# A four-layer graph network on one core: counts stored in fifths, input and second weight loaded in pieces inside the counting stage

## The chip, the cores and the metric

The kernel runs on one core of one Trainium2 chip. The metric is the device time of one execution in microseconds (us); the median of several executions is compared. All of the work below is on this one core's engines: TensorE (PE), VectorE (DVE), ScalarE (ACT), GpSimd (POOL), and SyncE (SP), which here only issues DMAs.

## The reference

1,250 nodes with 512 features, 20,000 edges sorted by destination, four layers, each as `x = layernorm(x + layer(x))`. Layers 0 and 1 are attention over the edges, layer 2 a degree-normalised aggregation, layer 3 four transformer blocks whose attention is masked by the edges. Every layer uses the edges only through how often a pair (source, destination) occurs. Cut to what matters for the first layer:

```python
s = HW @ a[:512]; t = HW @ a[512:]
e = leaky_relu(s[row] + t[col], 0.2)
m = segment_max(e, row); ex = exp(e - m[row])
att = ex / segment_sum(ex, row)[row]
agg = segment_sum(att[:, None] * h[col], row)      # 1250 x 512
```

## The kernel before

The kernel turns the edge list into a dense 1250 x 1250 matrix of counts and then works densely. The **counting stage** makes that matrix in 50 windows of 25 destinations, two windows to a *pair* (`PAIRS` is 25), all under fixed loops written out in program order on each engine:

- DVE builds one-hot rows for each chunk of 125 edges (`one_hot`, two instructions on L991 and L992). A window has three fixed chunks and at least one more in a loop whose length comes from a table. Every tenth window (0, 10, 20, 30, 40) DVE and PE each load 30 values of that table into registers with one instruction.
- PE multiplies the one-hots (L1473, in the loop L1490) into a bank of `psA`, three banks in turn, and runs two small warm-up products (L1476) after each fixed one.
- After a pair, ACT copies the bank to `ct[p % 3]` in SBUF (`copy_counts`, L628). Its copy for pair p first waits until the store of `ct` of pair p - 3 has landed: `act.wait_ge(ct_out[p % R], 32 * (p // R))`, with `R = 3`.
- After pair p, PE does the items of `items_after(p)`: the transposes of pair p - 1 (item "b", L1467), and after pairs 3, 6 and 9 a product for a row of scores (item "t", L1460). They alternate between the banks `psC` and `psD`. PE starts item q only when ACT has taken item q - 2 (`pe.wait_ge(item_taken, q - 1)`). ACT takes a "b" item with a copy into `cb` (L648) and a logarithm (L650), a "t" item with two copies (L640, L641). `cb` has two halves of PT; group g of five pairs uses half g % 2.
- SP stores, in this order for each p: `ct` of pair p to `count_t_dram` (two DMAs, 112 and 13 rows, L417 and L418), and behind pairs 6, 11, 16, 21 and 26 a whole group of `cb` to `count_dram` (two DMAs of 1,094 and 127 KB). From the third group on, ACT waits for the store of the group two back before it writes `cb`: `act.wait_ge(cb_out[g % 2], 32 * (g // 2))`.

Ahead of these stores SP's queue issues, in program order: the edges, `XT` (the transposed input, 2,500 KB, L403), fourteen small constants (L408), then `X` (2,500 KB, L409), three broadcasts (`bv_all`, `bias3`, `angle`, L410 to L412), a wait for `u_ready` (PE's first small products), and the second layer's weight `W_gatT` (1,024 KB, L414). Only then comes the store of pair 0.

After the counting stage DVE makes the first layer's scores, ACT their exponentials, PE turns them (L1503) and multiplies them with `X` (L1524). PE needs `W_gatT` just before (L1531, behind `layer_w_in`), and `X` for the first product (behind `x_in`). SP, after the last counts, waits for all their stores (`ct_out`, `cb_out`) and then issues the first spline weight (L439) and the mask stores.

Of the kernel before, what the change touches and what calls it, by code (L numbers as in the profile page):

```python
# [25 lines left out]
TP = 125  # L26
T = N // TP
FC = F // 128
# [7 lines left out]
PAIRS = WINDOWS // 2  # L36
# [55 lines left out]
def program(nc, a, out):  # L92

    ctx = ExitStack()
    with ctx:
# [11 lines left out]
        count_dram = scratch("count_dram", (T, TP, N))  # L107
# [6 lines left out]
        X = sb("X", [128, T, F])  # L114
# [4 lines left out]
        PT = MP[:, T * N:T * N + 2 * T * GW + R * N]  # L119
# [15 lines left out]
        wslot = [WS[:, FC * F * i:FC * F * (i + 1)].rearrange("p (c f) -> p c f", c=FC) for i in range(3)]  # L135
# [4 lines left out]
        def column(n):  # L140
# [106 lines left out]
        const_in, edges_in, rows_in, window_in, ident_in, x_in, xt_in = (  # L247
            sem(n) for n in ("const_in", "edges_in", "rows_in", "window_in", "ident_in", "x_in", "xt_in"))
# [25 lines left out]
        eye1, inv_ready, inv_taken, layer_w_in = (sem(n) for n in ("eye1", "inv_ready", "inv_taken", "layer_w_in"))  # L274
# [124 lines left out]
        def _(sp):  # L399
# [4 lines left out]
            for name, to in (("head_of", head_of[:, :, :]), ("minus_centre", centre),  # L404
# [1 line left out]
                             ("bq", q_bias), ("bk", bk), ("bm1", bm1), ("freqs", freq[0:64, :]),  # L406
                             ("f_b1", fb1[64:80, :]), ("f_b2", fb2), ("f_w1", fw[0:64, 0:16]), ("f_w2", fw[64:80, :])):
                sp.dma_start(to, a[name]).then_inc(const_in, 16)  # L408
            sp.dma_start(X[0:TP, :, :], a["x"].rearrange("(t p) f -> p t f", p=TP)).then_inc(x_in, 16)  # L409
            sp.dma_start(bv_all[0:TP, :], a["b_skip"].partition_broadcast(TP)).then_inc(bias_in, 16)  # L410
            sp.dma_start(bias3[0:TP, :], a["L2_b"].partition_broadcast(TP)).then_inc(bias_in, 16)
            sp.dma_start(angle, a["noise"].partition_broadcast(64)).then_inc(bias_in, 16)  # L412
            sp.wait_ge(u_ready, 1)
            sp.dma_start(wslot[2], a["W_gatT"].rearrange("(c p) f -> p c f", p=128)).then_inc(layer_w_in, 16)  # L414

            def rows_out(to, source, s):
                sp.dma_start(to[0:112], source[0:112]).then_inc(s, 16)  # L417
                sp.dma_start(to[112:TP], source[112:TP]).then_inc(s, 16)  # L418

            for p in range(PAIRS + 2):  # L420
                if p < PAIRS:
                    sp.wait_ge(ct_copied, p + 1)
                    rows_out(count_t_dram[p], ct[p % R], ct_out[p % R])
                if p == max(ROW_AT) + 1:
                    sp.wait_ge(item_taken, p + 2)
                    sp.dma_start(rows_dram[0:1, :], t_row[127:128, :]).then_inc(s_in, 16)
                if p == max(ROW_AT) + 2:
                    sp.wait_ge(s_in, 16)
                    sp.dma_start(s08[0:TP, :], rows_dram[0].rearrange("(t p) -> p t", p=TP), allow_slow_non_contiguous=True).then_inc(s_in, 16)
                if p >= 6 and p % 5 == 1:  # L430
                    g = p // 5 - 1
                    sp.wait_ge(cb_copied, 5 * (g + 1))
                    rows_out(count_dram[:, :, 2 * TP * g:2 * TP * (g + 1)].rearrange("j p c -> p j c"),
                             PT[:, 1500 + 2500 * (g % 2):4000 + 2500 * (g % 2)].rearrange("p (j c) -> p j c", j=T), cb_out[g % 2])
            for i in range(R):
                sp.wait_ge(ct_out[i], 32 * len(range(i, PAIRS, R)))
            for i in range(2):
                sp.wait_ge(cb_out[i], 32 * len(range(i, 5, 2)))
            sp.dma_start(pslot[0], a["spline_w"][0]).then_inc(w_in[0], 16)  # L439
            for t in range(T):  # L440
                sp.wait_ge(mask_ready, t + 1)
# [3 lines left out]
            for t in range(T):  # L445
                for k in range(TP // DW):
                    p, half = divmod(t * (TP // DW) + k, 2)
# [107 lines left out]
            for b in range(BLOCKS):  # L555
# [8 lines left out]
                for h in range(HEADS):  # L564
                    n = b * HEADS + h
                    for t in range(T):
# [4 lines left out]
                        what, p = piece_of(h, t - 1) if t else (None, 0)  # L571
# [6 lines left out]
                        i = T * n + t + 3  # L578
# [17 lines left out]
            for t in range(T):  # L596
                sp.wait_ge(x_normed, t + 1)
                sp.dma_start(outs[t][0:112], X[0:112, t, :]).then_inc(out_done, 16)
                sp.dma_start(outs[t][112:TP], X[112:TP, t, :]).then_inc(out_done, 16)
            sp.wait_ge(x_in, 16)  # L600
            sp.wait_ge(out_done, 2 * 16 * T)

        @block.gpsimd
# [15 lines left out]
        def _(act):  # L619
# [12 lines left out]
            def take_item(what):  # L632

                q = item[0]
                item[0] += 1
                bank = acc[q % 2]
                act.wait_ge(item_ready, q + 1)
                if what[0] == "t":
                    c0, w0 = COLS[what[1]]
                    act.activation(t_row[:, c0:c0 + w0], bank[:, 0:w0], ACT.Copy)  # L640
                    act.activation(t_row02[0:TP, c0:c0 + w0], bank[0:TP, 0:w0], ACT.Copy, scale=SLOPE).then_inc(item_taken, 1)  # L641
                else:
                    p = what[1]
                    g, k = divmod(p, 5)
                    blocks = bank[0:TP, 0:2 * QW].rearrange("p (h r c) -> p h r c", h=2, r=PARTS)
                    if g >= 2 and k == 0:
                        act.wait_ge(cb_out[g % 2], 32 * (g // 2))
                    act.activation(cb[g % 2][0:TP, :, :, 2 * DW * k:2 * DW * (k + 1)], blocks, ACT.Copy).then_inc(cb_copied, 1)  # L648
                    logs = log_c[0:TP, :, 2 * DW * p:2 * DW * (p + 1)].rearrange("p (r h) c -> p h r c", h=2)
                    act.activation(logs, blocks, ACT.Ln, bias=tiny[0:TP, :], scale=1.5).then_inc(item_taken, 1)  # L650
# [19 lines left out]
            def place0(t):  # L670
                act.wait_ge(turned, t + 1)
                g = min(g for g in range(len(GROUPS0)) if t < GROUPS0[g][1])
                at = TP * (t - GROUPS0[g][0])
                if t == GROUPS0[3][0]:
                    for i in range(R):
                        act.wait_ge(ct_out[i], 32 * len(range(i, PAIRS, R)))
                    for i in range(2):
                        act.wait_ge(cb_out[i], 32 * len(range(i, 5, 2)))
                act.activation(pt0[g][0:TP, :, at:at + TP], blocks_B[0:TP, :, 0:TP], ACT.Copy).then_inc(placed, 1)

            def take0(k):
# [28 lines left out]
            for n in range(1, 2 * NB):  # L710
                h, k = divmod(n, NB)
# [32 lines left out]
                if n in MASK_T_AT:  # L744
                    j = MASK_T_AT[n]
# [680 lines left out]
        def _(pe):  # L1426
# [97 lines left out]
                    mm = pe.matmul(acc[k % 2][:, 0:TP * (t1 - t0)], X[0:TP, j, 128 * c:128 * (c + 1)], pt0[g][0:TP, j, :], start=(j == 0), stop=(j == T - 1))  # L1524
                mm.then_inc(acc_ready, 1)

            pe.wait_ge(layer_w_in, 16)
            pe.wait_ge(att_done, 8)
            for f in range(FC):
                for o in range(FC):  # L1530
                    mm = pe.matmul(psA[:, 16 * f:16 * (f + 1)], wslot[2][:, o, 128 * f:128 * (f + 1)], att16[:, o, :], start=(o == 0), stop=(o == FC - 1))  # L1531
            mm.then_inc(u_ready, 1)
            pe.wait_ge(x_in, 16)
            turn_p(0)
            for k in range(A1):
                multiply0(k)
# [43 lines left out]
            for n in range(2 * NB):  # L1580
                h, k = divmod(n, NB)
# [42 lines left out]
                pe.wait_ge(xt_placed, t - 1)  # L1624
                turn_x1(t, turn_hi[t % 2])

            pe.wait_ge(layer_w_in, 16 * (1 + FC))
            turn_late(7)
            score_nodes(1)
            turn_late(8)  # L1630
# [43 lines left out]
            def fill(q):  # L1674
                what, k = fill_of(q)
                if what == "h":
                    if k >= 2:
                        pe.wait_ge(h_copied, 3 + k - 1)
                    else:
                        pe.wait_ge(s0_copied, len(BATCHES))  # L1680
                    for place in range(2):
                        g, t = H_PIECES[2 * k + place]
                        mm = project_h(bank_A[k % 2], place, g, t)
                    mm.then_inc(h_ready, 1)
                if what == "cond":
                    pe.wait_ge(h_copied, H_UNITS)
                    pe.wait_ge(cond_part_done, 1 + k)
                    at, w = COND_COLS[k]
                    for c in range(0, w, BANK):
                        n = min(BANK, w - c)  # L1690
                        for row in (0, 32, 64, 96):
                            mm = pe.matmul(psA[row:row + 32, c:c + n], fw[64:80, :], cond_h[:, at + c:at + c + n], start=True, stop=True)
                    mm.then_inc(cond_part_ready, 1)
                if what == "skip":
                    t, part = divmod(k, 2)
                    if k == 0:
                        pe.wait_ge(layer_w_in, 16 * (1 + 2 * FC))
                        pe.wait_ge(cond_part_done, 3)
                    if part == 0:
                        at_least(pe, skip_added, t - 1)  # L1700
                    for f in (2 * part, 2 * part + 1):
                        mm = pe.matmul(bank_A[t % 2][0:TP, :], tile_of(XT, f, t), skip_chunk[f], start=(f == 0), stop=(f == FC - 1))
                    if part:
                        mm.then_inc(skip_ready, 1)
# [28 lines left out]
            def project_h2(t):  # L1733
                pe.wait_ge(xt_placed, T + t + 1)
                if t == 0:
                    pe.wait_ge(layer_w_in, 16 * (1 + 3 * FC))
                    pe.wait_ge(acc_taken, A1 + N1 // 2)
                at_least(pe, h2_step, t - 1)
                for f in range(FC):
                    mm = pe.matmul(acc[t % 2][0:TP, :], tile_of(XT, f, t), skip_chunk[f], start=(f == 0), stop=(f == FC - 1))  # L1740
                mm.then_inc(h2_ready, 1)
# [243 lines left out]
```

## Time and profile before

| | us |
|---|---|
| median of 3 executions (lowest, highest) | 2738.66 (2734.43, 2740.51) |
| the profiled execution, its own time | 2740.45 |
| its span in the trace | 2738.6 |
| PE busy | 2600.5 (95%) |
| DVE busy | 1556.2 (57%) |
| ACT busy | 1111.2 (41%) |
| mean granted clock of PE | 0.978 of full |

The counting stage takes the first 160 us or so. Times of rows are us from the span's start. The profile's own time is 1.85 us over its span, and 1.8 us over the median.

### The profile page before, as it was taken

The page shows a single profiled execution, that of the slowest core. Times are in us where ns is not written, and L with a number is a line of the kernel's source. Part 1 is how long each engine was busy: PE and PEld are TensorE (multiplying, and loading weights), DVE is VectorE, ACT ScalarE, POOL GpSimd, SP SyncE. Part 2 cuts the span into 40 slices and gives each one's busy share as a digit, 9 for nine tenths or more (in the row PEclk, how much of TensorE's full clock was granted, in tenths as well). Part 3 has the DMA queues.
Part 4 walks back from the last instruction along what each step waited for, and adds up shares of the span by engine and source line. Part 5 has one row for each costly group of instructions (what it writes and reads, how often), then busy time and mean ns, then how long its engine had stood idle before and what let it go on. Part 6 is the DMA issues. An engine that isn't in the chain of part 4 may idle for free.

```text
span 2738.6 us, 38466 instructions
## 1 busy us (share of the span) xinstructions
PE 2600.5 (95%) x15124; PEld 1601.5 (58%) x15124; DVE 1556.2 (57%) x2662; ACT 1111.2 (41%) x1492; POOL 113.2 (4%) x96
## 2 busy tenths in 40 slices
PE   5789999999999799999999999999999999999998
PEld 4575444458877445666644566644666644566654
DVE  4683857619999544545435655345655455544553
ACT  2343644418988512544312544311544311544411
POOL 0000000010000001000011000010100010100010
PEclk8989999999999899999999999999999999999999
DMA  4343211201112213667302766402765502656702
GB/s 147 104 147 111 77 61 62 79 2 54 56 38 74 65 36 84 157 140 175 82 33 69 170 140 167 90 18 68 168 138 141 136 18 58 153 134 140 166 1 75
DMA packets 183504, 262.58 MB, mean 96 GB/s; under 512 B 16791, under 2 KB 135149, under 8 KB 180896
## 3 DMA queue, kind: packets, MB, share of 16 engines
q1 hardware_dynamic: 182509, 259.01, 36.5%
q8 instruction: 121, 1.98, 0.3%
q10 hardware_dynamic: 816, 1.12, 0.1%
q14 instruction: 58, 0.48, 0.1%
HBM read 225.63 MB, written 34.44 MB: 95 GB/s over the span
## 4 chain that ended last, share of the span: by engine, by line
PE 86%; DVE 4%; issue 4%; ACT 3%; SPq 2%; DMA 2%; DVEq 0%; ACTq 0%
PE psA L1818 12%; PE psC L1835 7%; PE psB L1862 7%; PE psB L1855 5%; PE psB L1835 5%; PE psD L1791 5%; PE psC L1791 5%; PE psB L1602 3%; PE psA L1602 3%; PE psC L1929 2%; PE psB L1650 2%; PE psD L1929 2%; PE psC L1602 2%; PE psD L1602 2%; PE psC L1524 2%
## 5 line engine op out<-in xcount | busy, mean ns | idle before, releaser
L886 ACT ACTIVATE MP<-MP,cols 125x1250 f32<-125x1250 f32 x160 | 214.0, 1338 | 440.9 <-DVE cols L1326 440.9
L1835 PE MATMUL psC<-MP 32*128 32x320 f32 (+1 forms) x1280 | 370.2, 438 | 6.6 <-DVE MP L1338 6.6
L1835 PE MATMUL psD<-MP 32*128 32x320 f32 (+1 forms) x1280 | 370.2, 438 | 0.0
L1835 PE MATMUL psB<-MP 32*128 32x290 f32 (+3 forms) x2560 | 370.2, 427 | 0.0
L1835 PEld LDWEIGHTS psB<-MP 32*128 32x128 f32 (+1 forms) x2560 | 292.0, 186 | 11.9 <-issue 0.3
L1338 DVE STREAM_TRANSPOSE MP<-MP 128x1280 f32<-128x1280 f32 x160 | 241.4, 1509 | 60.8 <-PE psB L1835 60.8
L1326 DVE CUSTOM_DVE_ANT_0 MP<-psA,OT 125x1250 f32<-125x1250 f32 x107 | 156.2, 1460 | 191.2 <-PE psA L1818 182.6
L1835 PEld LDWEIGHTS psC<-MP 32*128 32x128 f32 (+1 forms) x1280 | 233.3, 187 | 53.4 <-issue 20.7
L891 ACT ACTIVATE MP<-MP,cols 125x1250 f32<-125x1250 f32 x160 | 214.0, 1338 | 90.1 <-DVE cols L1331 90.1
L1835 PEld LDWEIGHTS psD<-MP 32*128 32x128 f32 (+1 forms) x1280 | 233.3, 187 | 0.0
L1862 PE MATMUL psB<-XT,WS 128*128 128x512 f32 (+1 forms) x576 | 216.3, 518 | 4.0 <-ACT MP L881 4.0
L1818 PE MATMUL psA<-MP 128*125 128x512 f32 (+1 forms) x480 | 190.3, 532 | 10.8 <-DVE cols L1326 10.6
L1818 PE MATMUL psA<-QK 128*125 128x512 f32 (+1 forms) x480 | 184.0, 518 | 4.9 <-DVE cols L1326 2.6
L616 POOL TENSOR_TENSOR X<-X,bias 125x512 f32<-125x512 f32 x80 | 100.2, 1270 | 1949.3 <-DVE MP L1290 1227.6
L1855 PEld LDWEIGHTS psB<-WS,XT 128*128 128x128 f32 (+1 forms) x1280 | 149.8, 189 | 12.6 <-issue 12.3
L1862 PEld LDWEIGHTS psB<-XT,WS 128*128 128x128 f32 x576 | 105.9, 189 | 86.7 <-issue 79.7
L1855 PE MATMUL psB<-WS,XT 128*128 128x128 f32 (+1 forms) x1280 | 155.8, 277 | 0.0
L1818 PEld LDWEIGHTS psA<-MP 128*125 128x125 f32 x480 | 87.2, 192 | 111.3 <-issue 96.7
L865 ACT ACTIVATE cols<-moments,eps 125x1 f32<-125x1 f32 x90 | 26.5, 295 | 309.1 <-DVE moments L1273 309.1
L1791 PE MATMUL psC<-WS,OT 128*125 128x512 f32 x320 | 144.6, 594 | 4.1 <-DVE OT L1359 4.1
L1818 PEld LDWEIGHTS psA<-QK 128*125 128x125 f32 x480 | 86.2, 187 | 105.5 <-issue 96.9
L1791 PE MATMUL psD<-WS,OT 128*125 128x512 f32 x320 | 143.9, 592 | 0.0
(331 smaller groups left out, 4337.6 us busy)
## 6 DMA issues: line engine op xcount, KB each, us to landing
OT<-mask_dram SPq DMA_DIRECT2D x107, 546.9 KB
MP<-mask_dram SPq DMA_DIRECT2D x53, 546.9 KB
MP<-value_dram SPq DMA_DIRECT2D x192, 128.0 KB, 4.5
MP<-in_spline_w SPq DMA_DIRECT2D x18, 1024.0 KB, 4.9
MP<-value_dram SPq DMA_DIRECT2D x64, 256.0 KB, 7.5
WS<-in_m_w SPq DMA_DIRECT2D x8, 1024.0 KB, 10.9
OT<-mask_dram SPq DMA_DIRECT2D x107, 63.5 KB
value_dram<-VH SPq DMA_DIRECT2D x48, 128.0 KB, 3.1
```

Of the source, the lines that this page charges most:

```text
L616: pool.tensor_tensor(X[0:TP, t, :], X[0:TP, t, :], bias3[0:TP, :], ALU.add).then_inc(bias3_added, 1)
L886: act.activation(p, p, ACT.Exp, bias=own(shift2, i), scale=-1.0, accum_out=own(den2, i)).then_inc(exped, 1)
L891: act.activation(p, p, ACT.Copy, scale=own(inv2, i)).then_inc(prob_ready, 1)
L1326: dve.tensor_tensor_reduce(strip_p[i % 2][0:TP, 0:N], psA[0:TP, 0:N], mask_slot[i % 3][0:TP, :], -1.0, NO_ROW, ALU.add, ALU.min, own(shift ...
L1338: dve.transpose(turned_at(n, t), strip_p[i % 2].rearrange("p (c x) -> p c x", x=128)).then_inc(turned, 1)
L1602: mm = pe.matmul(bank, basis[n % 3][:, c, TP * i:TP * (i + 1)], pslot[n % 3][:, c, :], start=(k == 0 and c == 0), stop=(k == NB - 1 and c ...
L1791: mm = pe.matmul(acc[t % 2][0:TP, :], tile_of(OT, f, t), w[:, f, :], start=(f == 0), stop=(f == FC - 1))
L1818: mm = pe.matmul(psA[0:TP, c0:c0 + w0], q[:, TP * t:TP * (t + 1)], k[:, c0:c0 + w0], start=True, stop=True)
L1835: mm = pe.matmul(strip_ps[a_][:, 0:T * w], values4[32 * a_:32 * a_ + rows, block, :], p_t[32 * a_:32 * a_ + rows, :, c, 32 * k:32 * k + w] ...
L1855: mm = pe.matmul(piece_ps[0:nodes.stop - nodes.start, DH * k:DH * (k + 1)], XT[:, f, nodes], wslot[2][:, f, DH * h:DH * (h + 1)], start=(f ...
L1862: mm = pe.matmul(piece_ps[:, 0:w0], wslot[s][:, f, DH * (h + 1):DH * (h + 2)], XT[:, f, c0:c0 + w0], start=(f == 0), stop=(f == FC - 1))
L1929: mm = pe.matmul(acc[k % 2][:, 0:w0], wslot[1][:, f, 128 * o:128 * (o + 1)], XT[:, f, c0:c0 + w0], start=(f == 0), stop=(f == FC - 1))
```

## The change

Six edits, all in the order and size of SP's DMAs; no instruction of PE, DVE or ACT is added or taken away.

1. `X` is no longer loaded in one DMA ahead of the counts, but as ten DMAs of 125 rows x 512 (250 KB), one behind each of pairs 10 to 19. The waits on `x_in` count 160 in place of 16.
2. `W_gatT` is no longer loaded in one DMA there either, but as four of 256 KB behind pairs 2 to 5. The waits on `layer_w_in` count accordingly.
3. The three broadcasts and the wait for `u_ready` stay ahead of the counts.
4. A group of `cb` is stored in five parts of two tiles each, two DMAs for each part, behind pairs 5g + 6 to 5g + 10; the last four parts follow behind the loop. The descriptors' shape (1,000-byte rows) is the same as before.
5. ACT's wait before it writes `cb` again is now for all ten DMAs of the group two back (160 in place of 32).
6. Behind a pair, the order on SP is: the store of `ct`, the two DMAs for the row of scores (pairs 10 and 11), a piece of `W_gatT` or `X`, a fifth of `cb`.

```diff
-            sp.dma_start(X[0:TP, :, :], a["x"].rearrange("(t p) f -> p t f", p=TP)).then_inc(x_in, 16)
             sp.dma_start(bv_all[0:TP, :], ...)
             sp.dma_start(bias3[0:TP, :], ...)
             sp.dma_start(angle, ...)
             sp.wait_ge(u_ready, 1)
-            sp.dma_start(wslot[2], a["W_gatT"].rearrange("(c p) f -> p c f", p=128)).then_inc(layer_w_in, 16)
...
+            def counts_out(g, part):
+                if part == 0:
+                    sp.wait_ge(cb_copied, 5 * (g + 1))
+                source = PT[:, 1500 + 2500 * (g % 2):4000 + 2500 * (g % 2)].rearrange("p (j c) -> p j c", j=T)
+                tiles = slice(2 * part, 2 * part + 2)
+                rows_out(count_dram[tiles, :, 2 * TP * g:2 * TP * (g + 1)].rearrange("j p c -> p j c"), source[:, tiles, :], cb_out[g % 2])
...
-                if p >= 6 and p % 5 == 1:
-                    g = p // 5 - 1
-                    sp.wait_ge(cb_copied, 5 * (g + 1))
-                    rows_out(count_dram[:, :, 2 * TP * g:2 * TP * (g + 1)]..., cb_out[g % 2])
+                if p in (2, 3, 4, 5):
+                    f = p - 2
+                    sp.dma_start(wslot[2][:, f, :], a["W_gatT"][128 * f:128 * (f + 1), :]).then_inc(layer_w_in, 16)
+                if 10 <= p < 10 + T:
+                    t = p - 10
+                    sp.dma_start(X[0:TP, t, :], a["x"][TP * t:TP * (t + 1), :]).then_inc(x_in, 16)
+                if p >= 6:
+                    counts_out(*divmod(p - 6, 5))
+            for k in range(PAIRS - 4, PAIRS):
+                counts_out(*divmod(k, 5))
...
-                        act.wait_ge(cb_out[g % 2], 32 * (g // 2))
+                        act.wait_ge(cb_out[g % 2], 160 * (g // 2))
```

## Rows read from the trace of the kernel before

**Rows 1.** Busy time by stretch: us, each engine's busy us, PEclk, DMA share, GB/s.

```profile
0.00:185.00 185.00, 127.74 (x795) 95.42 (x796) 119.80 (x483) 59.83 (x104) 0.75 (x6) 0.86 0.44 134
185.00:2738.60 2553.60, 2472.80 (x14332) 1506.08 (x14330) 1436.42 (x2180) 1051.36 (x1388) 112.41 (x90) 0.99 0.37 93
```

**Rows 2.** Waits of the first 185 us: total, times, longest.

```profile
ACT MP L628 <- PE psA L1473: 68.2, 23, 11.4
...
ACT MP L628 <- DMA count_t_dram<-MP: 18.6, 1, 18.6
...
PE psC L1467 <- ACT QK L641: 10.4, 1, 10.4
```

**Rows 3.** Timeline of SP, 14 to 40 us: start, duration, engine, line, operation.

```profile
14.34 0.33 SPq L409 DMA_DIRECT2D X<-in_x  x1
14.71 14.20 SPq L410 DMA_DIRECT2D bv_all<-in_b_skip  x1
...
34.42 2.93 SPq L417 DMA_DIRECT2D count_t_dram<-MP  x1
```

**Rows 4.** Timeline of ACT, 23 to 54 us (idle before, releaser in brackets).

```profile
23.08 0.59 ACT L628 ACTIVATE MP<-psA 125x500 f32<-125x500 f32 x1 [2.32 <-PE psA L1473]
...
50.22 0.59 ACT L628 ACTIVATE MP<-psA 125x500 f32<-125x500 f32 x1 [18.61 <-DMA count_t_dram<-MP]
...
51.18 0.61 ACT L641 ACTIVATE QK<-psC 125x512 f32<-125x512 f32 x1
```

**Rows 5.** Timeline of PE around windows 10 and 30.

```profile
35.80 2.74 PE L1460 MATMUL psC<-XT,WS 128*128 128x512 f32 x6
...
41.07 0.38 PE L1476 MATMUL psB<-ones_f 128*128 128x256 bf16 x2
51.84 1.20 PE L1467 MATMUL psC<-ident_sb,MP 125*125 125x125 f32 x4 [10.39 <-ACT QK L641]
59.92 0.46 PE L1473 MATMUL psA<-OT 125*125 125x250 bf16 x1 [6.87 <-issue]
...
114.25 0.47 PE L1473 MATMUL psA<-OT 125*125 125x250 bf16 x1 [7.08 <-DVE OT L992]
```

**Rows 6.** Timeline of DVE at windows 10, 20 and 30.

```profile
48.70 0.29 DVE L991 TENSOR_SCALAR OT<-VH,WS 125x250 bf16<-125x250 int16 x1 [7.84 <-issue]
...
85.81 0.29 DVE L991 TENSOR_SCALAR OT<-VH,WS 125x250 bf16<-125x250 int16 x1 [2.42 <-issue]
...
113.74 0.29 DVE L991 TENSOR_SCALAR OT<-VH,WS 125x250 bf16<-125x250 int16 x1 [7.61 <-issue]
```

**Rows 7.** Busy time by stretch again, for transfers and clock.

```profile
24.00:34.00 10.00, 8.66 (x61) 5.88 (x59) 8.27 (x39) 4.88 (x7) 0.00 (x0) 1.00 0.33 129
...
60.00:65.60 5.60, 4.91 (x21) 3.48 (x22) 4.19 (x19) 0.17 (x1) 0.00 (x0) 0.50 0.00 0
...
149.00:155.00 6.00, 5.29 (x38) 3.23 (x36) 5.30 (x26) 1.74 (x3) 0.00 (x0) 1.00 0.81 229
```

**Rows 8.** Timeline of SP at pair 10.

```profile
92.35 0.30 SPq L417 DMA_DIRECT2D count_t_dram<-MP  x1
...
93.14 0.26 SPq L426 DMA_DIRECT2D rows_dram<-QK  x1
```

**Rows 9.** Waits of SP's own queue, first 180 us.

```profile
SPq L438 <- DMA count_dram<-MP: 5.4, 1, 5.4
```

**Rows 10.** Timeline of ACT and PE at the first group's reuse.

```profile
95.97 0.59 ACT L648 ACTIVATE MP<-psD 125x500 f32<-125x500 f32 x1
...
99.31 0.59 ACT L628 ACTIVATE MP<-psA 125x500 f32<-125x500 f32 x1 [2.18 <-PE psA L1473]
...
102.95 0.60 PE L1467 MATMUL psD<-ident_sb,MP 125*125 125x125 f32 x4
```

**Rows 11.** DMA issues by line: KB each, median us to landing.

```profile
WS<-in_edge_rows SPq DMA_DIRECT2D x1, 78.1 KB, 2.3
```

**Rows 12.** The chain of work that ended last, 165 to 200 us.

```profile
174.35 4.34 PE psC L1524 x20
178.70 2.23 PE psD L1524 x20
```

More of the change, by code:

```diff
@@ L429, in _ @@
                     sp.dma_start(s08[0:TP, :], rows_dram[0].rearrange("(t p) -> p t", p=TP), allow_slow_non_contiguous=True).then_inc(s_in, 16)
-                if p >= 6 and p % 5 == 1:
-                    g = p // 5 - 1
-                    sp.wait_ge(cb_copied, 5 * (g + 1))
-                    rows_out(count_dram[:, :, 2 * TP * g:2 * TP * (g + 1)].rearrange("j p c -> p j c"),
-                             PT[:, 1500 + 2500 * (g % 2):4000 + 2500 * (g % 2)].rearrange("p (j c) -> p j c", j=T), cb_out[g % 2])
+                if p in (2, 3, 4, 5):
[8 more added lines that the diff above has]
+                counts_out(*divmod(k, 5))
             for i in range(R):
@@ L437, in _ @@
             for i in range(2):
-                sp.wait_ge(cb_out[i], 32 * len(range(i, 5, 2)))
+                sp.wait_ge(cb_out[i], 160 * len(range(i, 5, 2)))
             sp.dma_start(pslot[0], a["spline_w"][0]).then_inc(w_in[0], 16)
@@ L599, in _ @@
                 sp.dma_start(outs[t][112:TP], X[112:TP, t, :]).then_inc(out_done, 16)
-            sp.wait_ge(x_in, 16)
+            sp.wait_ge(x_in, 16 * T)
             sp.wait_ge(out_done, 2 * 16 * T)
@@ L677, in place0 @@
                     for i in range(2):
-                        act.wait_ge(cb_out[i], 32 * len(range(i, 5, 2)))
+                        act.wait_ge(cb_out[i], 160 * len(range(i, 5, 2)))
                 act.activation(pt0[g][0:TP, :, at:at + TP], blocks_B[0:TP, :, 0:TP], ACT.Copy).then_inc(placed, 1)
@@ L1525, in multiply0 @@
                 mm.then_inc(acc_ready, 1)
-            pe.wait_ge(layer_w_in, 16)
+            pe.wait_ge(layer_w_in, 16 * FC)
             pe.wait_ge(att_done, 8)
@@ L1532, in _ @@
             mm.then_inc(u_ready, 1)
-            pe.wait_ge(x_in, 16)
+            pe.wait_ge(x_in, 16 * T)
             turn_p(0)
@@ L1625, in turn_late @@
                 turn_x1(t, turn_hi[t % 2])
-            pe.wait_ge(layer_w_in, 16 * (1 + FC))
+            pe.wait_ge(layer_w_in, 16 * 2 * FC)
             turn_late(7)
@@ L1696, in fill @@
                     if k == 0:
-                        pe.wait_ge(layer_w_in, 16 * (1 + 2 * FC))
+                        pe.wait_ge(layer_w_in, 16 * 3 * FC)
                         pe.wait_ge(cond_part_done, 3)
@@ L1735, in project_h2 @@
                 if t == 0:
-                    pe.wait_ge(layer_w_in, 16 * (1 + 3 * FC))
+                    pe.wait_ge(layer_w_in, 16 * 4 * FC)
                     pe.wait_ge(acc_taken, A1 + N1 // 2)
```

## The prediction

> **What bounds the kernel now.** I read the busy time by stretch first. After 185 us PE is busy for 2472.8 of 2553.6 us, while it is busy for only 127.7 of the first 185 us [rows 1]. So whatever delays the start of that long PE stretch is paid in full, and the change lies wholly in the stretch before it. Next come the waits there [rows 2]. ACT's 68.2 us for PE are 23 short pauses of an engine with little to do. The one large wait for a transfer is ACT's copy of a pair on the landing of a count store, 18.6 us, once. Beside it stands a single wait of PE, 10.4 us, on ACT's copy of the score row. The timelines show that these are one event.
>
> SP issues `X` at 14.34. The next DMA, 125 rows for `bv_all`, occupies SP for 14.20 us, to 28.91; the rest of that preamble lasts until the first count store at 34.42 [rows 3]. That store's source was ready at 23.08 + 0.59 = 23.67, when ACT ended the copy of pair 0 [rows 4]. It has landed by the time ACT can copy pair 3, at 50.22, which waits for it: 18.61 us [rows 4]. PE did the score product of pair 3 until 35.80 + 2.74 = 38.54 and the heads of pair 4 until 41.07 + 0.38 = 41.45; its next item needs the bank that ACT has not yet emptied, and PE stands still until 51.84, 10.39 us [rows 5]. After that item PE loads its table values, and the first product of window 10 starts at 59.92 [rows 5]. DVE has loaded its own table by then: its first one-hot of window 10 is at 48.70, after 7.84 us in which it waited for nothing that the profile shows [rows 6]. In the same stretch the transfers were one 125-row load: a DMA share of 0.33 at 129 GB/s from 24 to 34 us, clock 1.00 [rows 7]. The 2,500 KB of `X` at that rate take 2,560 KB / 129 GB/s = 19.8 us, which fits 14.34 to about 34.
>
> **Part 1: `X` and `W_gatT` leave the head of SP's queue.** SP comes to the first store once the small preamble is issued and u_ready has come; the first copy of pair 0 ended at 23.67, so the store is issued then in place of 34.42. How soon must it land to cost nothing? I take ACT's work from the rows: the copy of pair 3, 0.59, then the score row's two copies, which ended 51.79 - 50.81 = 0.98 us after it [rows 4]. PE wants the bank at 41.45, so the store must be there by 41.45 - 0.98 - 0.59 = 39.9. The isolated landing is short; the other bound is the store before, 34.42 to 50.2, which is 15.8 us behind all that was queued [rows 3, 4]. Even that from 23.67 gives 39.5. I take the wait of PE as wholly gone: **-10.4 us**. ACT's other 8.2 of the 18.6 us lie beside PE and DVE work and bring nothing.
>
> What is late next: PE's item starts at 41.45, and the first product of window 10 comes 59.92 - 51.84 = 8.08 us later, at 49.53 [rows 5]. DVE's first one-hots come at 48.70 and are 0.45 us long with both instructions, at most 49.2 [rows 6]. So DVE is just ahead of PE, and no part of the 10.4 is lost to it; but nothing more can be won either, since DVE's own table load stood beside the wait. That load is 7.84 us at window 10, 2.42 at 20 and 7.61 at 30 [rows 6]. It doesn't follow the traffic: at window 30 it is as long as at window 10, with `X` long in place. So I leave it at 7.8. Were it the traffic's doing and fell to 2.4, both engines would gain 5.4 us more. I keep that as the lower end.
>
> The clock: before, PE is granted 0.50, the lower of its two levels (1.2 GHz), from 60.0 to 65.6, and works 4.91 us of it [rows 7]. After, the idle time is that of the loads alone, about 7 us as at window 30 [rows 5], where PE also pauses. I expect the same slow pair behind it, so 0. The bound: the first 20 products of the long stretch took 4.34 us where the next 20, of the same count, took 2.23 [rows 12]. One such group of work falling to the other level moves the time by 2.1 us either way; I allow two, 4.2.
>
> **Part 2: the pieces behind the pairs.** `W_gatT`: four DMAs of 256 KB behind pairs 2 to 5, needed only after the last pair: 0. `X`: ten pieces of 250 KB. At 129 GB/s [rows 7] each takes 2.0 us. A store of `ct`, 244 KB, and a fifth of a group, also 244 KB, at the 229 GB/s of a stretch that stores counts [rows 7] take 1.1 us each. Together 4.2 us of a pair's 3.6 (99.31 to 102.95 [rows 10]) if nothing overlaps, so over pairs 10 to 14 the queue could grow by 3.0 us; a `ct` store has three pairs, about 10.9 us, to land, and then come the 7 idle us at window 30 [rows 5]. SP issues five DMAs for a pair, at 0.30 and 0.40 us [rows 8] some 1.8 us of its 3.6. `X` is complete behind pair 19, some 30 us ahead of the product that reads it at 174.35 [rows 12]. Cost 0.
>
> **Part 3: groups in fifths.** What ACT waits for moves closer. Before, group 0 left behind pair 6 and was needed behind pair 11. Now its last fifth leaves behind pair 10, after the `ct` store (92.35), the row DMA (93.14) and a piece of `X` [rows 8], so by 94.5, and ACT wants it at 95.97 [rows 10]. From its issue it needs, for the piece ahead of it, 2.0, its own 1.1 and a landing of about 2.3 (what 78 KB alone took [rows 11]), 5.4 in all: 99.9. ACT then waits some 3.9 us. Is that paid? The item is 0.48 + 0.67 = 1.15 us long [rows 10], and the copy of pair 12, due at 99.31, slips by 1.7. But PE wants this bank only for the item behind pair 13, at 102.95 [rows 10]: with 1.15 for the item and 0.59 for that copy there are 1.3 us in hand. Nothing reaches PE: 0. The upper bound is a landing that takes as long as the whole last group's, 5.4 us [rows 9], plus the 2.0 of the piece: 101.9, which exposes 0.7 us. At pairs 15 and 20 the same wait has a longer pair behind it (or no piece of `X`), so at most 0.7 each, **0 to 2.1 us**; I take 0.
>
> A rule speaks against this edit. The wait of SP for the whole last group was 5.4 us for 1.22 MB [rows 9], and 78 KB took 2.3 [rows 11]. The Trainium skill (DMA: Bandwidth & Descriptors, "Anatomy of one DMA" and "Bandwidth") gives every DMA a fixed part of about 2.0 us and advises batches of 1 MiB and more; the small load's 2.3 us agrees. By an estimate from that page, five small stores in place of one pay four fixed parts more, 8 us for a group if they came one after another, and if ACT sat out one such group the time would be 2736.3 in place of 2728.3; they are issued without waiting for each other, a pair apart, so by it too only the last one's landing counts.
>
> **Part 4: the end of the stage.** Behind the last pair SP now issues ten DMAs of fifths in place of two, some 8 x 0.35 = 2.8 us more, and with them wait the first spline weight and the mask stores. None of these is read before the long PE stretch is under way: 0; bound 2.8.
>
> **Sum.** 2740.45 (own time of the profiled execution; span 2738.6) - 10.4 + 0 + 0 + 0 = 2730.05. That execution is 1.8 us above the median of 2738.66; from the median the same sum is **2728.3 us**, a gain of 0.38%. About 0.2%, 5.5 us, is what a measurement of this kernel can tell from no change.
>
> **Rivals.**
>
> *A. The wait moves to the reuse of `cb` (slower).* Five engines' worth of `X` piece ahead of each fifth delays the last one, at pairs 10, 15 and 20. It speaks for it that the fifth has 1.5 us where the group had five pairs. Free until it lands 6.7 us after 94.5. To end 5.5 us above today it must give back 10.4 and 5.5 over three places, 5.3 us each, so each last fifth would need 12.0 us from issue to landing. The store behind the big loads took 15.8 [rows 3, 4], so such times exist; but 1.1 us of fifth, 2.0 us of piece and 2.3 us of landing don't make it. Time then: 2744.2 or more. Chance 0.04.
>
> *B. SP's queue stays blocked (within 0.2%).* The 14.20 us at L410 could be the work of `XT`, issued at the same queue before `X`, and not of `X`; then the first store still leaves late. Each microsecond that it lands after 39.9 costs one. With half the stall left, 2733.5; with all, 2738.7. Against it stand the rows: the traffic from 24 to 34 us is at the rate of one 125-row load, and only `X` is that long [rows 7]. Chance 0.08.
>
> *C. The gain is there and partly given back (within 0.2%)*: two or more groups of products at the lower clock, 4.2 us, and the bounds of parts 3 and 4, 2.1 and 2.8. Together they leave 1.3 of 10.4: up to 2737.4. Chance 0.10.
>
> *D. The table load shrinks too*: -10.4 - 5.4, 2722.9. Chance 0.06; faster.
>
> **Chances and range.** The forecast holds 0.72. Faster is the forecast and D, with 0.02 of the nearer part of C: 0.80. Within is most of B and C: 0.16. Slower 0.04. The range goes down to D and the 2.9 us by which the clock may help it, 2720, and up to a gain of 3.7 us, with the clock's 4.2 and the bound of 2.1 against it, 2735. Left out are A and the worse halves of B and C, under 0.2 in all.
>
> **What would show it.** Right: the first store of `count_t_dram` at about 23.7 us; no wait of ACT L628 on a transfer; no wait of PE L1467 on ACT near 41 us; PE's first product of window 10 near 49.5; the first of the long run of L1524 near 174.35 - 10.4 = 164.0; L991's pauses of 7.8 and 7.6 us unchanged; short waits of ACT L648 on `count_dram`, with no wait of PE behind them. Wrong: SP still standing at L410 for many microseconds; PE waiting for ACT behind pair 13 or 17; L991's first long pause at 2.4; the stretch after the start of L1524 longer than the 2738.6 - 174.35 = 2564.3 us of before by more than 4 us.

## The result, and the profile after

| | before | changed |
|---|---|---|
| median of 20 executions, us | 2734.32 | 2725.99 |
| lowest, highest | 2724.91, 2747.94 | 2719.40, 2737.01 |
| span of the profiled execution | 2738.6 | 2718.1 |
| PE's first long run of products with `X` starts at | 174.35 [rows 12] | 167.48 |
| from there to the end of the span | 2564.3 | 2550.6 |

The ratio is 0.9971, 95% interval 0.9959 to 0.9984: 7.9 us faster, between 4.4 and 11.2. Timed again beside experiments 9 and 11 the same kernel came to 0.9983 (0.9965 to 1.0001), an interval that just reaches no change. The predicted 2728.3 lies 2.3 us over the median.

The spans differ by 20.5 us, and most of that is not the change. The stretch from the start of those products to the end has the same instructions in both kernels, and its length in thirteen profiled executions, those of both kernels and of all experiments below, ran from 2550.6 to 2569.8 us, mean 2560.4. The changed kernel's profile is the shortest of them, and a second profile of the very same program is the longest. So the start of that stretch, not the span, is the measure of the counting stage.

Busy time by stretch, changed kernel (columns as in [rows 1]; the cut is put at 175 us, some 10 us earlier, as the stretch moved):

```profile
0.00:175.00 175.00, 124.62 (x768) 92.13 (x769) 116.77 (x479) 56.98 (x100) 0.75 (x6) 0.87 0.46 139
175.00:2718.10 2543.10, 2468.26 (x14358) 1505.18 (x14357) 1439.57 (x2183) 1055.16 (x1392) 112.51 (x90) 0.99 0.37 94
```

The waits of its first 185 us, against [rows 2]:

```profile
ACT MP L638 <- PE psA L1483: 68.9, 22, 14.0
...
ACT MP L658 <- DMA count_dram<-MP: 9.0, 3, 4.5
ACT QK L650 <- PE psC L1470: 7.3, 3, 3.1
```

The 18.6 us of ACT for a `count_t_dram` store are gone, and so are the 10.4 us of PE for ACT's copy. New is a wait of the "b" item's copy for `count_dram`, three times, 9.0 us. (On ACT, PE and DVE, L638 is L628 of before, and so on: ten lines on.) The timelines of SP, against [rows 3] and [rows 8]:

```profile
14.80 0.32 SPq L409 DMA_DIRECT2D bv_all<-in_b_skip  x1
...
15.55 0.47 SPq L411 DMA_DIRECT2D condT<-in_noise  x1
23.46 0.33 SPq L415 DMA_DIRECT2D count_t_dram<-MP  x1
...
82.29 0.35 SPq L415 DMA_DIRECT2D count_dram<-MP  x1
...
85.30 0.30 SPq L434 DMA_DIRECT2D cols<-rows_dram  x1
85.64 4.40 SPq L440 DMA_DIRECT2D X<-in_x  x1
```

The broadcasts take 0.32 to 0.47 us each in place of 14.20, and the first count store leaves at 23.46 in place of 34.42. PE, at the places of [rows 5]:

```profile
40.98 0.60 PE L1477 MATMUL psC<-ident_sb,MP 125*125 125x125 f32 x4
48.66 0.46 PE L1483 MATMUL psA<-OT 125*125 125x250 bf16 x1 [7.08 <-DVE OT L1002]
...
105.39 0.47 PE L1483 MATMUL psA<-OT 125*125 125x250 bf16 x1 [9.64 <-DVE OT L1002]
```

And the chain of work that ended last, where [rows 12] has 174.35:

```profile
167.48 4.20 PE psC L1534 x20
```

PE's item that began at 51.84 begins at 40.98, and window 10 starts at 48.66 in place of 59.92: 11.3 us earlier. At window 30 its pause has grown from 7.08 to 9.64 us. DVE shows the same, at windows 10, 20, 30 and 40, against [rows 6]:

```profile
47.75 0.29 DVE L1001 TENSOR_SCALAR OT<-VH,WS 125x250 bf16<-125x250 int16 x1 [7.20 <-issue]
...
74.68 0.29 DVE L1001 TENSOR_SCALAR OT<-VH,WS 125x250 bf16<-125x250 int16 x1 [2.41 <-issue]
...
104.88 0.29 DVE L1001 TENSOR_SCALAR OT<-VH,WS 125x250 bf16<-125x250 int16 x1 [10.16 <-issue]
...
131.71 0.29 DVE L1001 TENSOR_SCALAR OT<-VH,WS 125x250 bf16<-125x250 int16 x1 [3.93 <-issue]
```

These are the loads of the table values. At window 30: 10.16 us, before 7.61; at window 40: 3.93, where the kernel before has 2.40 (its row, at 138.35 us). ACT at the first reuse of the count buffer, against [rows 10]:

```profile
83.89 0.59 ACT L638 ACTIVATE MP<-psA 125x500 f32<-125x500 f32 x1 [1.81 <-PE psA L1483]
88.96 0.59 ACT L658 ACTIVATE MP<-psD 125x500 f32<-125x500 f32 x1 [4.49 <-DMA count_dram<-MP]
...
90.01 0.59 ACT L638 ACTIVATE MP<-psA 125x500 f32<-125x500 f32 x1
```

The last fifth, issued by 83.1, let ACT go on at 88.96. ACT lost 4.49 us and had caught up by the time PE needed the bank: PE's item behind pair 13 starts at 91.53, and the 11.24 us between ACT's copies of pairs 11 and 14 are the same in both kernels.

**Where the stage's 6.9 us come from.** Copies of a pair by ACT, before less changed: pair 2, 29.80 - 29.49 = 0.3; pair 5, 65.43 - 54.16 = 11.3; pair 14, 106.55 - 95.13 = 11.4; pair 15, 119.77 - 110.90 = 8.9; pair 16, 8.2; pair 19, 8.2; pair 20, 143.09 - 136.45 = 6.6; pair 24, 6.9. So 11.0 are won in one step at pairs 3 to 5, 2.5 are lost at the load of window 30, 0.7 behind it, 1.5 at the load of window 40. Another 0.2 come back behind window 40. The 0.7 lie beside a lower clock: PE stands longer at window 30, and the granted clock is 0.50, the lower level (1.2 GHz), for 2.1 us of pair 16, where before it was back at 1.00 half a microsecond into it.

### The profile page after: what moved, and what is told of

Same layout as the page of the kernel before. It is cut to its first block, busy times and chain, and to the rows that moved or that the text cites. A ratio compares the mean times of both kernels' runs of the same rounds, so it can differ in the third digit from the quotient of the medians.

```text
span 2718.1 us, 38519 instructions
## 1 busy us (share of the span) xinstructions
PE 2592.9 (95%) x15124; PEld 1597.3 (59%) x15124; DVE 1556.3 (57%) x2662; ACT 1112.1 (41%) x1492; POOL 113.3 (4%) x96
## 4 chain that ended last, share of the span: by engine, by line
PE 87%; DVE 4%; issue 4%; ACT 3%; DMA 1%; DVEq 0%; SPq 0%; ACTq 0%
PE psA L1828 12%; PE psC L1845 7%; PE psB L1872 7%; PE psB L1865 5%; PE psB L1845 5%; PE psD L1801 5%; PE psC L1801 5%; PE psB L1612 3%; PE psA L1612 3%; PE psC L1939 3%; PE psB L1660 2%; PE psD L1939 2%; PE psC L1612 2%; PE psD L1612 2%; PE psC L1534 2%
## 5 line engine op out<-in xcount | busy, mean ns | idle before, releaser
L1828 PE MATMUL psA<-MP 128*125 128x512 f32 (+1 forms) x480 | 184.4, 519 | 4.9 <-DVE cols L1336 4.6
```

Of the source, the lines that this page charges most:

```text
L1828: mm = pe.matmul(psA[0:TP, c0:c0 + w0], q[:, TP * t:TP * (t + 1)], k[:, c0:c0 + w0], start=True, stop=True)
```

## The experiments

All but the last three are one profiled execution each, judged by the start of the first long run of products (before 174.35, one profile; changed 167.48; the same changed kernel in a second profile 168.64, so about 1 us is noise) and by the pauses of DVE at the table loads. The second number says more, as it repeats closely where little is in flight: 7.20 to 7.26 us at window 10 in the six profiles with the table unmoved and the input in pieces, 2.40 to 2.42 at window 20. With much in flight it repeats less well. The two profiles of the changed kernel have 10.16 and 10.14 us at window 30, but 3.93 and 3.52 at window 40, and the two of the padded table (experiments 8 and 11) have 4.60 and 5.27 at window 30. So 8.55 can't be told from 8.75 below, nor 9.89 from 10.16, while 7.6 and 10.2 are far apart.

**1. Whole groups again.**

```diff
-                if p >= 6:
-                    counts_out(*divmod(p - 6, 5))
-            for k in range(PAIRS - 4, PAIRS):
-                counts_out(*divmod(k, 5))
+                if p >= 6 and p % 5 == 1:
+                    group_out(p // 5 - 1)
```

`group_out` stores a whole group in two DMAs, and the waits on `cb_out` count 32 for each group again.

> The changed kernel, but each group of counts is stored whole as before; input and weight stay in pieces. Judged by the start of the first long run of products with the input (174.35 us before, 167.48 in the changed kernel) and by the table loads of DVE and PE at window 30 (7.1 and 7.6 us before, 9.7 and 10.0 changed). Theory X (the ten input pieces lengthen the table loads): still 9.5 to 10 us at window 30, start near 167.5. Rival F (the fifths do it): 7.1 to 7.6 us at window 30, start near 164 to 165. Both: no wait of ACT for a landing at the reuse of the count buffer, as the group has five pairs again; if that wait cost PE anything, the start is earlier by it.

Start 165.97. DVE's pauses at windows 30 and 40:

```profile
104.70 0.29 DVE L997 TENSOR_SCALAR OT<-VH,WS 125x250 bf16<-125x250 int16 x1 [9.89 <-issue]
...
129.59 0.29 DVE L997 TENSOR_SCALAR OT<-VH,WS 125x250 bf16<-125x250 int16 x1 [2.40 <-issue]
```

9.89 at window 30 with no fifth anywhere: with the input pieces in the queue the load is long, fifths or not. Whether the pieces do it themselves, or by holding up the group's store (issued at 89.26, 5.2 us before this load; in the kernel before at 97.40, 8.4 us before it), is not separated. Window 40 is back at 2.40. ACT waits for no store of counts at all. PE's start is 1.5 us earlier, no more than the loads at windows 40 and 30 are shorter (1.53 and 0.27); so ACT's 9.0 us of waits in the changed kernel cost PE nothing that can be seen here.

**2. The fifths alone** (input and weight at the head, as before the change).

> Only the fifths; input and second weight are loaded at the head of SP's queue as before. The stall theory: ACT waits 18 to 19 us for the first count store again, and the run of products starts at 173.5 to 175. Theory X: table loads at window 30 as before, 7.1 to 7.6 us. Rival F: 9.5 us or more there, start at 176 or later.

Start 177.36, 3.0 us later than the kernel before. The waits of its first 180 us:

```profile
ACT MP L635 <- DMA count_t_dram<-MP: 18.5, 1, 18.5
...
PE psC L1474 <- ACT QK L648: 10.3, 1, 10.3
```

DVE's pauses at windows 30 and 40:

```profile
114.79 0.29 DVE L998 TENSOR_SCALAR OT<-VH,WS 125x250 bf16<-125x250 int16 x1 [8.55 <-issue]
...
140.23 0.29 DVE L998 TENSOR_SCALAR OT<-VH,WS 125x250 bf16<-125x250 int16 x1 [2.40 <-issue]
```

The stall is back in full, so the fifths have no part in the gain. The start is 2.4 us past the expected band, and the load at window 30 is 8.55: neither theory's number. With the fifths alone it is 0.9 us longer than before; with the input pieces in the queue, by experiment 1, 2.3 us. Of the 3.0 us by which the products start later, ACT's copies place about 1 at this load and the other 1.9 in pairs 16, 20 and 21, beside a lower clock: from 120 to 124 us it is 0.56, in the kernel before 0.97.

**3. The weight at the head, input in pieces.**

```diff
             sp.wait_ge(u_ready, 1)
+            for f in range(FC):
+                sp.dma_start(wslot[2][:, f, :], a["W_gatT"][128 * f:128 * (f + 1), :]).then_inc(layer_w_in, 16)
...
-                if p in (2, 3, 4, 5):
-                    f = p - 2
-                    sp.dma_start(wslot[2][:, f, :], a["W_gatT"][128 * f:128 * (f + 1), :]).then_inc(layer_w_in, 16)
```

> The changed kernel with the second layer's weight (1,024 KB) loaded ahead of the counts, input in pieces as changed. The stall theory, by which the input's 125-row load alone blocks the queue: no wait of ACT for a count store before pair 10, start of the products at 167 to 168. Rival: the weight takes part in the stall; then ACT waits some us at pair 3 and the start is later by up to that wait.

No wait of ACT for a count store before pair 10: the weight alone makes no stall. DVE's pauses at windows 30 and 40 are 10.31 and 3.58 us, as in the changed kernel. The start, 169.51, is 1.5 us over the expected band. It was lost ahead of window 10: the table load begins at 41.4 us, in the changed kernel's first profile at 40.2 and in its second at 42.2. Busy time from 34 to 38 us, for this kernel and the changed kernel's first profile:

```profile
34.00:38.00 4.00, 4.00 (x11) 1.93 (x10) 2.00 (x10) 0.59 (x1) 0.00 (x0) 0.62 0.20 63
```

```profile
34.00:38.00 4.00, 4.00 (x14) 2.00 (x15) 2.37 (x12) 0.59 (x1) 0.00 (x0) 1.00 0.36 100
```

PE is busy for all 4 us in both, at a mean clock of 0.62 here and of 1.00 there; the second profile of the changed kernel has 0.57. So the late starts of these two profiles go with a lower clock in pairs 3 and 4, which one and the same program shows in one execution and not in the other.

**4. The input at the head, the weight in pieces.**

> The changed kernel with the input loaded in one DMA ahead of the counts, weight in pieces. The stall theory: SP stands about 14 us at the DMA behind it again, the first count store leaves near 33 us; without the weight's 1,024 KB between them it lands some us sooner than before, near 42 to 47, so the start of the products is at 168 to 173 with table loads of 7.1 to 7.6 us at window 30 (theory X). If the input were not the blocker, the start would be near 164.

SP's timeline:

```profile
14.12 0.32 SPq L409 DMA_DIRECT2D X<-in_x  x1
14.48 14.09 SPq L410 DMA_DIRECT2D bv_all<-in_b_skip  x1
```

The waits of its first 180 us:

```profile
ACT MP L636 <- DMA count_t_dram<-MP: 14.8, 1, 14.8
...
PE psC L1475 <- ACT QK L649: 6.6, 1, 6.6
```

The input's one DMA alone makes SP stand 14.09 us and brings the stall back: 6.6 us of PE in place of 10.4, with the weight's 1,024 KB no longer in front of the first store. Start 172.08. Of the 10.4 us of PE's wait, then, all hang on the input's place, and 3.8 of them only while the weight is there as well. The load at window 30 is 8.69, over the 7.1 to 7.6 expected and close to experiment 2's 8.55: the fifths are in both. Not tried was the input at the head as 112 and 13 rows, so it stays open how much of the 14 us is its size and how much its shape. `XT`, as large and in 128 rows, stands at the head in every version, and the longest that SP stood behind it in the changed kernel was 3.95 us.

**5. Each input piece as 112 and 13 rows.**

```diff
-                    sp.dma_start(X[0:TP, t, :], a["x"][TP * t:TP * (t + 1), :]).then_inc(x_in, 16)
+                    sp.dma_start(X[0:112, t, :], a["x"][TP * t:TP * t + 112, :]).then_inc(x_in, 16)
+                    sp.dma_start(X[112:TP, t, :], a["x"][TP * t + 112:TP * (t + 1), :]).then_inc(x_in, 16)
```

> The changed kernel, each input piece of 125 rows split into 112 and 13 rows as the count stores are. The 125-row piece ran at a DMA share of 0.33. If that is what makes the pieces queue up: share well above 0.33 while pieces move, the transfers done before the load at window 30 is over, ACT's waits of 4.5 and 3.9 us at the reuse of the count buffer fall under 3. Theory X in its form 'transfers in flight lengthen the load': load at window 30 between 7.5 and 9 us, start of the products at 165 to 167. If the number of DMAs counts and not their length in time: no change, 167.5.

Busy time during the load of window 30, this kernel:

```profile
97.00:99.00 2.00, 0.00 (x0) 0.00 (x0) 0.00 (x0) 0.08 (x1) 0.00 (x0) 0.85 0.81 238
99.00:101.00 2.00, 0.00 (x0) 0.00 (x0) 0.00 (x0) 0.00 (x0) 0.00 (x0) 0.50 0.44 143
101.00:103.00 2.00, 0.00 (x0) 0.00 (x0) 0.00 (x0) 0.00 (x0) 0.00 (x0) 0.50 0.00 0
```

And of the changed kernel:

```profile
103.00:105.00 2.00, 0.00 (x0) 0.00 (x0) 0.12 (x1) 0.00 (x0) 0.00 (x0) 0.50 0.32 120
```

Nothing moves any more from 101 us on, where pieces of the changed kernel still run at a share of 0.32 at 103 to 105. Start 166.06 and ACT's longest wait of 2.5 us are as expected; the pause at window 30, 9.30, is over the 7.5 to 9 expected, though nothing moved in its last 3 us. A share of 0.33, as a 125-row DMA shows alone [rows 7], is close to 5 of 16 engines (0.31). The Trainium skill (DMA: Bandwidth & Descriptors, "Why a DMA increments its semaphore by 16 and not by 1") gives a DMA the largest number of engines up to 16 that divides the slowest dimension of both its sides, which is 5 for 125 rows and 16 for 112. The 0.33 agrees with the 5; the 0.81 at 97 to 99 us holds stores as well, so the 16 is not seen by itself.

**6. Input pieces away from the loads** (pairs 6 to 8, 16 to 18, 21 to 24).

> The changed kernel with the ten input pieces behind pairs 6 to 8, 16 to 18 and 21 to 24, so that none is in flight at the table loads of windows 20, 30 and 40. Theory X: 7.1 to 7.6 us at window 30 and 2.3 to 2.9 at window 40 again, start of the products 3.5 to 4.5 us earlier than the changed kernel's, 163 to 164. Rival F: loads as in the changed kernel, start near 167.5.

DVE's pauses at windows 20, 30 and 40:

```profile
75.80 0.29 DVE L1001 TENSOR_SCALAR OT<-VH,WS 125x250 bf16<-125x250 int16 x1 [3.55 <-issue]
...
104.01 0.29 DVE L1001 TENSOR_SCALAR OT<-VH,WS 125x250 bf16<-125x250 int16 x1 [8.75 <-issue]
...
130.69 0.29 DVE L1001 TENSOR_SCALAR OT<-VH,WS 125x250 bf16<-125x250 int16 x1 [3.76 <-issue]
```

Start 166.46: only 1.0 of the 3.5 to 4.5 us came, no more than noise. Window 30 falls from 10.16 to 8.75, the level of the fifths alone (experiment 2 has 8.55), and window 20 now pays: 3.55 in place of 2.41. A piece spared at one load was met at another. "The input pieces do it" was too narrow. Busy time over the load of window 30, in the order of what was moved, for the kernel before, this one, and the changed kernel:

```profile
105.80:113.50 7.70, 1.33 (x10) 1.01 (x10) 0.34 (x2) 1.74 (x3) 0.00 (x0) 0.77 0.20 62
```

```profile
94.90:103.60 8.70, 1.34 (x10) 1.02 (x10) 0.36 (x3) 1.75 (x3) 0.00 (x0) 0.70 0.30 89
```

```profile
94.30:104.60 10.30, 1.33 (x10) 1.01 (x10) 0.41 (x3) 1.75 (x3) 0.00 (x0) 0.75 0.57 192
```

Pause at window 30 against the rate in its stretch: 7.61 us at 62 GB/s (before), 8.55 at 90 (experiment 2), 8.75 at 89, 9.30 at 141 (experiment 5), 9.89 at 176 (experiment 1), 10.16 at 192.

At other windows the rate does not set it. This kernel at window 20, then experiment 1 at window 40:

```profile
71.90:75.00 3.10, 2.86 (x18) 2.53 (x18) 0.35 (x2) 1.18 (x4) 0.00 (x0) 1.00 0.51 161
```

```profile
126.80:129.50 2.70, 1.34 (x10) 1.02 (x10) 0.39 (x3) 1.74 (x3) 0.00 (x0) 0.88 0.45 159
```

The rates are alike, and both have a piece of the input and a store of `ct` in flight; the first has fifths beside them. The pauses are 3.55 us and 2.40, that is, lengthened and not. The load of window 0 is hardly lengthened either, with `XT` coming in at the highest rate of all. The changed kernel's record of it (in ns), and the traffic beside it:

```profile
L1011 DVEq TENSOR_LOAD <-WS x1: 2572/2572/2572, 11.3 to 11.3; - x1
```

```profile
11.30:13.90 2.60, 2.05 (x10) 2.05 (x10) 0.00 (x0) 0.00 (x0) 0.00 (x0) 1.00 0.99 327
```

2.57 us at 327 GB/s, against 2.32 for window 20's. So the kind of transfer matters and not only the rate: loads from DRAM alone did little, and the clear lengthenings all have stores of counts among what is in flight. Which store, or which pair of them, was not separated.

**7. The table two words further on.**

```diff
-        table = WS[0:1, 2500:2500 + 3 * WINDOWS].bitcast(I32)
+        table = WS[0:1, 2502:2502 + 3 * WINDOWS].bitcast(I32)
```

> The changed kernel with the table of windows two words (8 bytes) further on. Theory A (the address within the row decides whether a load of 30 values is short or long): the long loads change places, windows 0, 20 and 40 take 7 us or more and windows 10 and 30 about 2.5 (with 1 to 2.5 us more where transfers are in flight). Rival W (it goes by the window, the program or the traffic): no change, long at 10 and 30.

DVE's pauses at windows 0, 10, 20, 30 and 40:

```profile
18.44 0.29 DVE L1001 TENSOR_SCALAR OT<-VH,WS 125x250 bf16<-125x250 int16 x1 [7.46 <-issue]
...
48.47 0.29 DVE L1001 TENSOR_SCALAR OT<-VH,WS 125x250 bf16<-125x250 int16 x1 [2.42 <-issue]
...
80.23 0.29 DVE L1001 TENSOR_SCALAR OT<-VH,WS 125x250 bf16<-125x250 int16 x1 [7.78 <-issue]
...
105.89 0.29 DVE L1001 TENSOR_SCALAR OT<-VH,WS 125x250 bf16<-125x250 int16 x1 [4.36 <-issue]
...
137.30 0.29 DVE L1001 TENSOR_SCALAR OT<-VH,WS 125x250 bf16<-125x250 int16 x1 [8.88 <-issue]
```

Long and short change places, as theory A has it. The 5 us between them are the address's, and what traffic adds (4.36 - 2.42 = 1.9 at window 30) comes on top of either. The start is 173.63: three long loads in place of two.

**8. The table laid out 32 words for ten windows.**

```diff
-        table = WS[0:1, 2500:2500 + 3 * WINDOWS].bitcast(I32)
+        table = WS[0:1, 2500:2500 + 32 * (WINDOWS // LOADED)].bitcast(I32).rearrange("p (g k) -> p g k", k=32)
...
-            dve.tensor_copy(table[:, :], psC[0:1, 2 * EC:2 * EC + 3 * WINDOWS]).then_inc(table_ready, 1)
+            dve.tensor_copy(table[:, :, 0:3 * LOADED], psC[0:1, 2 * EC:2 * EC + 3 * WINDOWS].rearrange("p (g k) -> p g k", k=3 * LOADED)).then_inc(table_ready, 1)
...
-nc.values_load_multi_w_load_instructions(table[0:1, 3 * w:3 * (w + LOADED)], engines=[mybir.EngineType.DVE])
+nc.values_load_multi_w_load_instructions(table[0:1, w // LOADED, 0:3 * LOADED], engines=[mybir.EngineType.DVE])
```

`LOADED` is 10. The last pair of lines stands in PE's program too, and is changed there in the same way.

> The changed kernel with the table laid out 32 words for each ten windows in place of 30, so that each load starts where window 0's does, modulo 128 bytes. Theory A: all loads about 2.3 to 2.9 us without traffic, windows 10 and 30 some 5 us shorter each, start of the products 9 to 11 us earlier, 157 to 159. Rival W: no change, 167.5.

DVE's pauses at windows 10, 20, 30 and 40:

```profile
44.13 0.29 DVE L1001 TENSOR_SCALAR OT<-VH,WS 125x250 bf16<-125x250 int16 x1 [2.40 <-issue]
...
70.53 0.29 DVE L1001 TENSOR_SCALAR OT<-VH,WS 125x250 bf16<-125x250 int16 x1 [2.40 <-issue]
...
95.52 0.29 DVE L1001 TENSOR_SCALAR OT<-VH,WS 125x250 bf16<-125x250 int16 x1 [4.60 <-issue]
...
121.47 0.29 DVE L1001 TENSOR_SCALAR OT<-VH,WS 125x250 bf16<-125x250 int16 x1 [3.89 <-issue]
```

Start 157.23, 10.3 us before the changed kernel. The two long loads lost 4.8 and 5.6 us.

**9 to 11. Timed together, five rounds.** All was put together: padded table, whole groups, input pieces of 112 and 13 rows behind pairs 5 to 7, 15 to 17, 20 to 23.

> The changed kernel with the padded table, whole groups, and the input pieces split 112 and 13 and put behind pairs 5 to 7, 15 to 17 and 20 to 23, away from the table loads. If gains of the stage add up: loads 2.3 to 3.0 us at every window, start of the long run of products at 152 to 155 us, 20 us before that of the kernel before; time about 20 us less than the kernel before, ratio near 0.9925. Rival (the stage's gain is lost in the stretch behind it, by the clock or by later transfers): the start as expected but a ratio no better than 0.996.

> The changed kernel itself, beside the others on the same chip: ratio 0.997, start at 167 to 168. If the stage's gain of 6.9 us is the whole gain, the ratio stays within 0.996 to 0.9985.

> The changed kernel with the padded table alone: start near 157.2 us again, 10 us before the changed kernel; ratio near 0.9935 if a microsecond of the stage is a microsecond of the whole; about 0.997 if it is not.

The medians are of 18, 12, 7 and 6 executions. The starts are of one profile each; that of the kernel before is the 174.35 of its one profile.

| kernel | start of the products | won in the stage | median | ratio (95%) |
|---|---|---|---|---|
| before | 174.35 | | 2734.98 | |
| changed, again | 168.64 | 5.7 | 2730.54 | 0.9983 (0.9965 to 1.0001) |
| changed, padded table | 157.11 | 17.2 | 2719.38 | 0.9944 (0.9925 to 0.9964) |
| all together | 154.15 | 20.2 | 2716.00 | 0.9925 (0.9906 to 0.9944) |

DVE's pauses of the last, at windows 10 and 30:

```profile
42.38 0.29 DVE L999 TENSOR_SCALAR OT<-VH,WS 125x250 bf16<-125x250 int16 x1 [2.41 <-issue]
...
92.40 0.29 DVE L999 TENSOR_SCALAR OT<-VH,WS 125x250 bf16<-125x250 int16 x1 [3.68 <-issue]
```

The 3.68 at window 30 is over the 2.3 to 3.0 expected; windows 20 and 40 have 2.40. The gain of the stage is the gain of the whole within the intervals: 20.2 us are 0.74% of 2735, where the ratio says 0.75%; 17.2 are 0.63%, where it says 0.56%; 5.7 are 0.21%, where it says 0.17%. The version with everything beats both kernels; its six times, at most 2718.03, all lie under the changed kernel's twelve, at least 2719.61.

## Why the prediction was right, and where it was not

*What bounds the kernel* and *part 1* held. The first store leaves at 23.46 (predicted 23.7), no wait of ACT's pair copy on a transfer is left, PE's wait of 10.39 us is gone, window 10 starts at 48.66 (49.5). The step was 11.0 us against 10.4. The 0.6 more lie mostly behind PE's item, from which it is 7.68 us to the first product of window 10 in place of 8.08, and beside them DVE's load is shorter (a pause of 7.20 in place of 7.84). That the input is the blocker, and not the other loads at the head, is shown by experiments 3 and 4; that the fifths are not, by 2.

*One step of part 1 failed, and it reaches into part 2:* the statement "It doesn't follow the traffic: at window 30 it is as long as at window 10", and with it "L991's pauses of 7.8 and 7.6 us unchanged" and the cost of 0 for part 2. The loads do follow the traffic, by up to 2.5 us, and the change puts traffic on them: 2.5 us at window 30 and 1.5 at window 40, with 0.7 of clock behind. These 4.7 us were in no term of the sum, and they make up the start of the products: 167.48, where the prediction names 164.0. The inference was too quick: two long loads were compared, one with much traffic and one with little, and the 0.2 us between them were read as "no effect", while the difference of 5 us between windows 10 and 20 had no explanation at all. It has one now, the address (experiments 7 and 8). So window 10 of the kernel before is the odd one: 7.84 us under full traffic, 0.6 over the 7.20 of the changed kernel with little. Why the same rate adds 0.6 there and 2.5 at window 30 stays open. The transfers in flight differ in kind: large loads and the stores of `ct` there, fifths among them here. That the kind matters is shown (experiment 6), which kind does it is not.

*Part 3* held in mechanism and size: ACT waits at the reuse of the buffer, predicted 3.9 us for the first, measured 4.49, then 3.9 and 0.6, and nothing reaches PE (experiment 1). The last fifth let ACT go on 5.9 us after the end of its issue, estimated 5.4. The fixed part of about 2.0 us, which the prediction gives to every DMA, is in the Trainium skill (DMA: Bandwidth & Descriptors, "Anatomy of one DMA") a fit for DMAs issued from GpSimd, and these are issued from SP; no run here shows that share by itself, and the 8 us for a group were not paid, as ACT's longest wait was 4.49. *Part 2* missed a second thing that cost nothing: SP stood 4.40 us at the piece of `X` behind pair 11, just after the DMA that gathers the score row.

*Part 4* and the stretch behind: the products start 15.4 us after the copy of pair 24, as before (152.07 to 167.48, and 158.96 to 174.35); nothing was added. The sign of being wrong that was set for the stretch behind, more than 4 us over 2564.3, can't tell: the changed kernel has 2550.6 in one profile and 2569.8 in the other.

The total came out near all the same, in part by luck. The stage gained 11.0 - 4.7 = 6.3 us, and 6.9 with the 0.3 of a quicker start, the 0.2 behind window 40 and rounding; the whole gained 7.9 (4.4 to 11.2), and the interval holds both this and the 10.4 of the sum. The forecast was taken from a median of 2738.66 of three executions of the kernel before, and that of twenty is 2734.32. From there the same sum gives 2723.9, 2.1 us under the measured median in place of 2.3 over it. The upper end of the range has a slip as well: 10.4 less 4.2 and 2.1 leaves a gain of 4.1, not 3.7. Of the rivals, B (queue stays blocked) and D (the load shrinks to 2.4) are refuted, A (the wait moves to the buffer) happened without its price, and C (part of the gain is given back) is nearest to what happened, by another mechanism than the one it named.

## What to carry to other kernels

A large load at the head of the queue that also carries a pipeline's stores costs the time by which the first store lands after it is needed (here at 50.2 against 39.9), not the time by which it leaves late; look for the stretch in which the issuing engine stands on a small DMA behind a big one. Before calling a pause fixed, find out why its siblings are shorter: here the same instruction made a pause of 2.4 or 7.6 us, and the explanation was worth more (10 us) than the change. When only a short stage is touched, measure the start of the next one; the spans of single executions differed by more than the whole effect.

## What the runs showed of the hardware that was not expected

- One load of 30 values from SBUF into an engine's registers is seen, where little is in flight, as a pause of 2.40 to 2.42 us or of 7.2 to 7.6 on DVE, by its start address: two words further on exchange the two (experiment 7), a pitch of 128 bytes in place of 120 makes all short (8). Which power of two counts was not tried.
- Transfers in flight lengthen that load: up to a pause of 10.31 us for a long one (experiment 3), up to 5.27 for a short one (experiment 11). The rate alone does not say by how much: at some 160 GB/s a short one made 2.40 in experiment 1 and 3.55 in experiment 6, and at 327 GB/s of loads alone its own record is 2.57 us, against 2.32 with little in flight.
- A 125-row load ran at a DMA share of 0.33; the same rows as 112 and 13 were moved sooner (experiment 5).
- The same program had a mean clock of 1.00 from 34 to 38 us in one execution and 0.57 in another, and its next load of table values began at 40.2 and 42.2; 0.4 of these 2.0 us were there before.
